# Attention and soft-MoE layer on one core: the slot bias moves into the logit weights, maxima get one rounded part, and GpSimd adds slot pairs for the denominators

**Trace summary.** One profiled execution on the slowest core, in us unless ns is written; L12 is line 12 of the kernel. 1 busy time (PEld: TensorE's weight loads), 2 busy tenths in 40 slices (PEclk: granted clock), 3 DMA queues, 4 the chain that ended last, 5 costly groups with the idle time before them and its releaser, 6 DMA issues. The chain is left out here.

```text
span 1226.2 us, 22921 instructions
## 1 busy us (share of the span) xinstructions
PE 971.0 (79%) x7855; PEld 663.2 (54%) x7872; DVE 878.9 (72%) x1555; ACT 397.0 (32%) x760; POOL 419.7 (34%) x445
## 2 busy tenths in 40 slices
PE   2467776777767777767465799999998999999995
PEld 1356555566556556556353455655665555555552
DVE  6666766676776668676345699999998387777774
ACT  1113333224333323333142133333333343333330
POOL 1433533444453444454131344456766000000000
PEclk9768988998898899899688899999999799999998
DMA  2443345543335554334604411111110000000000
GB/s 68 111 110 86 89 84 118 110 109 101 88 79 99 113 112 100 90 81 100 128 12 118 101 48 45 49 48 46 45 49 24 1 1 9 9 9 9 9 9 18
DMA packets 89253, 80.72 MB, mean 66 GB/s; under 512 B 11152, under 2 KB 65968, under 8 KB 88976
## 3 DMA queue, kind: packets, MB, share of 16 engines
q1 hardware_dynamic: 88368, 79.49, 27.7%
q10 hardware_dynamic: 832, 0.53, 0.3%
HBM read 44.06 MB, written 23.33 MB: 55 GB/s over the span
## 5 line engine op out<-in xcount | busy, mean ns | idle before, releaser
L1044 POOL TENSOR_TENSOR e<-e,rden_d 128x1024 f32<-128x1024 f32 x64 | 125.3, 1958 | 99.5 <-DVE rden_d L1145 99.1
L566 DVE TENSOR_REDUCE mx<-score 128x2 f32<-128x256 f32 x128 | 53.9, 421 | 140.8 <-PE score L773 140.6
L453 ACT ACTIVATE pt<-score 128x768 f32<-128x768 f32 x128 | 103.8, 811 | 132.7 <-PE score L757 132.4
L399 POOL TENSOR_SCALAR_AFFINE_SELECT pt<-pt 128x512 f32<-128x512 f32 x128 | 82.7, 647 | 174.9 <-ACT pt L453 174.5
L757 PE MATMUL score<-qs,ks 128*128 128x128 f16 x768 | 76.3, 246 | 72.0 <-DMA qs<-max_d 66.2
L1374 ACT ACTIVATE ec<-lg_c,sbias 128x512 f32<-128x512 f32 x128 | 88.1, 688 | 121.6 <-PE lg_c L1440 121.6
L388 POOL TENSOR_TENSOR rot<-prod 128x1024 f32<-128x1024 f32 x32 | 75.3, 2353 | 143.7 <-DVE prod L574 143.7
L1254 PE MATMUL xacc<-e,xd 128*128 128x512 f32 x256 | 120.5, 593 | 1.9 <-POOL e L1044 1.1
L1467 PE MATMUL yps<-ec,yt 128*128 128x512 f32 x256 | 116.2, 599 | 5.8 <-DVE ec L1398 5.8
L574 DVE TENSOR_TENSOR prod<-proj,rope 128x512 f32<-128x512 f32 x128 | 84.9, 687 | 42.0 <-PE proj L745 41.6
L1084 ACT ACTIVATE e<-lg 128x1024 f32<-128x1024 f32 x64 | 65.5, 1024 | 136.4 <-PE lg L1238 136.4
(11 more groups left out here) (164 smaller groups left out, 2138.0 us busy)
## 6 DMA issues: line engine op xcount, KB each, us to landing
ks<-rope_d SPq DMA_DIRECT2D x48, 256.0 KB
qs<-rope_d SPq DMA_DIRECT2D x48, 256.0 KB
rope_d<-rh SPq DMA_DIRECT2D x32, 256.0 KB, 2.2
rope_d<-rl SPq DMA_DIRECT2D x32, 256.0 KB, 2.0
xth<-xT2h SPq DMA_DIRECT2D x64, 64.0 KB, 1.8
xtl<-xT2l SPq DMA_DIRECT2D x64, 64.0 KB, 1.9
xd<-xn SPq DMA_DIRECT2D x64, 64.0 KB, 1.9
ks<-content_d SPq DMA_DIRECT2D x48, 64.0 KB
```

The source lines that it names most:

```text
L399: pool.affine_select(out=diag, in_=diag, compare_op=ALU.is_ge, fill=0.0, base=0, pattern=[[0, 4], [1, 128]], channel_multiplier=-1).then_i ...
L453: act.activation(pt[:, (u // 2) % 2, b:b + 2, :], score[:, 0:2, 0:384], ACT.Exp, scale=SCALE).then_inc(exp_done, 1)
L1044: pool.tensor_tensor(w, w, rden[:, r % 2, :].unsqueeze(2) .broadcast_to([128, HALF_E, SLOTS]), ALU.mult).then_inc(scaled, 1)
```

**Starting point.**

| what | value |
|---|---|
| median of 3 runs | 1244.64 us (1244.14 to 1245.61) |
| profiled execution, span of its records | 1226.2 us |
| TensorE (PE) busy | 971.0 us, 79% |
| VectorE (DVE) busy | 878.9 us, 72% |
| GpSimd (POOL) busy | 419.7 us, 34% |
| ScalarE (ACT) busy | 397.0 us, 32% |
| between 745 and 850 us, inside dispatch: PE, DVE, POOL, ACT busy | 104.2, 101.2, 57.8, 34.0 us of 105 |
| first logit matmul of dispatch after attention | about 658 us |

**Task.**

```python
x = x + attention(layernorm(x))            # x: 16 x 256 x 128; 16 heads, causal
x = x + ffn(layernorm(x))

# ffn: 64 experts, 32 slots each, 2048 (expert, slot) columns
logits = (einsum('tzd,ed->tze', x, phi_w) + phi_b).reshape(t, z, 64, 32)
D = softmax(logits, axis=3)                # over the 32 slots of an expert: dispatch
C = softmax(logits, axis=2)                # over the 64 experts of a slot: combine
X_tilde = clip(einsum('tznp,tzd->npd', D, x), -33000.0, 65000.0)
X_tilde = tanh(normalise(X_tilde))         # mean and variance over d
Y_tilde = einsum('npd,ndH->npH', X_tilde, expert_w) + expert_b[:, None, :]
Y = einsum('tznp,npH->tzH', C, Y_tilde)
```

**Patch.** The bias no longer has matmuls of its own. Since a token's values sum to zero, row 0 of the transposed slot weights is subtracted from the other 127 rows, and the bias is the 128th row; the tokens' transpose starts at column 1 and ends with a column of ones. The 127-row copies of row 0 come by a DMA into `prod`, and VectorE subtracts them in attention's last step. The maxima over slots and over experts are no longer split into three parts: their transposes are copied to one fp32r part. GpSimd's splitting of the maxima over experts goes, and so does VectorE's splitting of those over slots. In dispatch GpSimd adds the exponentials of slot s and slot s + 16 of each expert into `pairs`, 512 columns for a tile, after it has scaled the tile before; VectorE sums the 16 pair sums of each expert, directly ahead of the reciprocal of the same tile, between the two reductions of maxima.

```diff
         rot = sb("rot", [128, 2, NS // 2])
-        bias = rot[:, 0, :].bitcast(BF16)
-        shift_raw = rot[0:3 * HALF_E, 1, :]
+        shift_raw = rot[0:ROWS, 1, :]
+        pairs = rot[:, 0, :].rearrange("p (a n s) -> p a n s", a=2, n=HALF_E)
...
         mp = sb("mp", [128, 2, 2, HEADS], F16)
-        x2s, xn2s = sb("x2s", [128, 2, D]), sb("xn2s", [128, 2, D])
+        x2s = sb("x2s", [128, 2, D])
+        xn2s = sb("xn2s", [128, 2, D + 1])
         vp = sb("vp", [128, 2, 2, HEADS * 32 + 32])
...
         rden, outT = sb("rden", [128, T]), sb("outT", [128, T])
+        phi0 = prod[:, 0].rearrange("p c a t -> p (c a t)")
...
                     if isinstance(k, int) and k == BATCH - 1:
-                        sp.dma_start(raw[:, :], phi_t).then_inc(phi_in, 16)
-                        sp.dma_start(braw[:, :],
-                                     phi_b.rearrange("(s c) -> s c", c=NCH)).then_inc(b_in, 16)
+                        sp.dma_start(raw[0:127, :], phi_t[1:128, :]).then_inc(phi_in, 16)
+                        sp.dma_start(raw[127:128, :], phi_b.unsqueeze(0)).then_inc(phi_in, 16)
+                        sp.wait_ge(rope_sum, 2 * BATCH)
+                        sp.dma_start(phi0[0:127, :], phi_t[0:1, :].broadcast_to([127, NS])
+                                     ).then_inc(phi_in, 16)
                         sp.wait_ge(rope_lo, 2 * BATCH)
                         sp.dma_start(shift_raw, c_dshift).then_inc(shift_in, 16)
-                        sp.wait_ge(bias_zero, 1)
-                        for i in range(3):
-                            sp.wait_ge(bpart_ready, i + 1)
-                            sp.dma_start(bias[32 * i:32 * i + 1, :]
-                                         .rearrange("a (s c) -> a s c", c=NCH),
-                                         bpart[:, i, :]).then_inc(bias_in, 16)
                     if prev:
...
                 def step(pair, par, late, prev, cur, nxt, ahead):
                     k = 2 * pair + par
-                    if isinstance(k, int) and k == BATCH - 1:
-                        pool.wait_ge(rope_lo, 2 * BATCH)
-                        pool.wait_ge(rope_hi, 2 * BATCH)
-                        pool.memset(bias, 0.0).then_inc(bias_zero, 1)
...
-                        act.wait_ge(phi_in, 16)
+                        act.wait_ge(phi_ready, 1)
                         act.wait_ge(proj_done, UNITS * BATCH)
                         act.activation(high[:, :], raw[:, :], ACT.Copy).then_inc(high_ready, 1)
...
-                        dve.wait_ge(b_in, 16)
-                        rest = braw
-                        for i in range(3):
-                            dve.tensor_copy(bpart[:, i, :], rest[:, :]).then_inc(bpart_ready, 1)
-                            if i < 2:
-                                dve.wait_ge(bpart_ready, i + 1)
-                                bias_chain.link(dve.tensor_tensor(brest[:, :], rest[:, :],
-                                                                  bpart[:, i, :], ALU.subtract))
-                                rest = brest
+                        dve.wait_ge(phi_in, 48)
+                        dve.tensor_tensor(raw[0:127, :], raw[0:127, :], phi0[0:127, :],
+                                          ALU.subtract).then_inc(phi_ready, 1)
                     if ahead:
...
                             for i in range(2):
-                                ins = pe.transpose(misc[:, 128 * i:128 * i + 128], xn2s[:, i, :],
+                                ins = pe.transpose(misc[:, 128 * i:128 * i + 128], xn2s[:, i, 1:],
                                                    ident[:, :])
...
         xd = [sb(f"xd{i}", [128, D]) for i in range(4)]
-        ones_b = sb("ones_b", [128, 128], BF16)
-        identb = sb("identb_d", [128, 128], BF16)
-        md = sb("md", [128, HALF_E])
-        mdp = sb("mdp", [128, 3, HALF_E], F32R)
-        mdT = sb("mdT", [3 * HALF_E, 2, 128], F32R)
+        md = sb("md", [128, ROWS])
+        mdT = sb("mdT", [ROWS, 2, 128], F32R)
         mc = sb("mc", [128, TILES, SLOTS])
-        mc2, mcm, resc = sb("mc2", [128, SLOTS]), sb("mcm", [128, 2, SLOTS]), sb("resc", [128, SLOTS])
-        mcp = sb("mcp", [128, 3, SLOTS], BF16)
+        mc2, mcm = sb("mc2", [128, SLOTS]), sb("mcm", [128, 2, ROWS])
         e = sb("e", [128, 4, HALF])
         den, rden = sb("den_d", [128, HALF_E]), sb("rden_d", [128, 2, HALF_E])
-        shift = sb("shift", [3 * HALF_E, HALF], F32R)
-        rawc = sb("rawc", [3 * SLOTS, 128])
+        shift = sb("shift", [ROWS, HALF], F32R)
+        rawc = sb("rawc", [ROWS, 128])
...
                                            .broadcast_to([128, HALF_E, SLOTS]),
                                            ALU.mult).then_inc(scaled, 1)
-                    if make == 1:
-                        cmc.start(t)
-                        wait(pool, mcm_ready, t + 1)
-                        wait(pool, mc_ps, t)
-                        wait(pool, mcp_ready, t)
-                        link = cmc.link
-                        settle(pool, passed)
-                        link(pool.tensor_copy(mcp[:, 0, :], mcm[:, r % 2, :]))
-                        link(pool.tensor_tensor(resc[:, :], mcm[:, r % 2, :], mcp[:, 0, :],
-                                                ALU.subtract))
-                        settle(pool, passed)
-                        link(pool.tensor_copy(mcp[:, 1, :], resc[:, :]))
-                        pool.tensor_tensor(mcp[:, 2, :], resc[:, :], mcp[:, 1, :],
-                                           ALU.subtract).then_inc(mcp_ready, 1)
+                    if shifts is not None:
+                        wait(pool, exp_done, u)
+                        wait(pool, den_sum, u - 2)
+                        w = e[:, (r - 1) % 4, :].rearrange("p (n s) -> p n s", s=SLOTS)
+                        pool.tensor_tensor(pairs[:, (r - 1) % 2], w[:, :, 0:SLOTS // 2],
+                                           w[:, :, SLOTS // 2:], ALU.add).then_inc(paired, 1)
                 steps(pool, step)
...
                             act.activation(mcT[:, bass.ds(128 * tile, 128)],
-                                           tp[0:96, 1, 0:64].bitcast(BF16),
+                                           tp[0:ROWS, 1, 0:128],
                                            ACT.Copy).then_inc(mcT_ready, 1)
                 steps(act, step)
-                act.wait_ge(c_in, 48)
+                act.wait_ge(c_in, 32)
                 act.activation(shift_c[:, :], rawc[:, :], ACT.Copy).then_inc(cast, 1)
...
                     def reciprocal():
                         if norm is not None:
+                            wait(dve, paired, u - 1)
+                            wait(dve, den_ready, u - 2)
+                            dve.tensor_reduce(den[:, :], pairs[:, r % 2], AX.X,
+                                              ALU.add).then_inc(den_sum, 1)
                             wait(dve, den_sum, u - 1)
...
                         by_slot = lg[:, b, :].rearrange("p (n s) -> p n s", s=SLOTS)
                         by_expert = lg[:, b, :].rearrange("p (n s) -> p s n", s=SLOTS)
-                        cmd.start(u)
                         wait(dve, lg_done, u + 1)
                         wait(dve, md_ps, u)
-                        wait(dve, md_ready, u)
-                        cmd.link(dve.tensor_reduce(md[:, :], by_slot, AX.X, ALU.max), reciprocal)
-                        cmd.link(dve.tensor_copy(mdp[:, 0, :], md[:, :]))
-                        dve.tensor_tensor(mdp[:, 1, :], md[:, :], mdp[:, 0, :].bitcast(F32),
-                                          ALU.subtract).then_inc(md_ready, 1)
+                        dve.tensor_reduce(md[:, 0:HALF_E], by_slot, AX.X,
+                                          ALU.max).then_inc(md_ready, 1)
+                        reciprocal()
                         mc_t = mc[:, bass.ds(t, 1), :].rearrange("p a s -> p (a s)")
                         if make == 1:
                             wait(dve, mcm_ready, t)
                         dve.tensor_reduce(mc_t if make == 0 else mc2[:, :], by_expert, AX.X,
                                           ALU.max).then_inc(mc_read, 1)
-                    if shifts is not None:
-                        wait(dve, exp_done, u)
-                        wait(dve, den_ready, u - 1)
-                        dve.tensor_reduce(
-                            den[:, :], e[:, (r - 1) % 4, :].rearrange("p (n s) -> p n s", s=SLOTS),
-                            AX.X, ALU.add).then_inc(den_sum, 1)
                     if make == 1:
                         wait(dve, mc_read, u + 1)
-                        wait(dve, mcp_ready, t - 1)
-                        dve.tensor_tensor(mcm[:, b, :], mc2[:, :], mc_t,
+                        wait(dve, mc_ps, t - 1)
+                        dve.tensor_tensor(mcm[:, b, 0:SLOTS], mc2[:, :], mc_t,
                                           ALU.max).then_inc(mcm_ready, 1)
...
```

(85 more changed lines are left out.)

**Forecast.** VectorE and TensorE, full before, would allow under 3.9 us a tile, but a 4.30 us ring through GpSimd would bound dispatch: about 9 us more, plus 2 us in attention's last step, nothing in combine; 1255 us, range 1239 to 1267.

**After the run.** Change in run time: +3.0%.

The changed kernel took 1278.03 us (median of 4 runs, 1275.80 to 1279.63) beside 1245.12 us for the kernel before: ratio 1.030, 95% interval 1.023 to 1.037 (the quotient of the two medians is 1.026). It is slower by 33 us and lies outside the range of 1239 to 1267 us. The profiled execution took 1279.63 us, with a span of 1277.9 us. A launch was 1.7 us longer than its span here, so the profiled execution of the kernel before, with a span of 1226.2 us, was about 17 us faster than the median of its launches: the two traces are 51.7 us apart, the medians 33.

What follows compares the result with a forecast made beforehand.

Steps and rivals of the forecast that it cites:

- the term for attention's last step: Attention's last step: VectorE's subtraction of 2048 columns, up to 2.7 us, behind a second 1 MB load; 2 us added.
- The way to a faster kernel that I named: Dispatch: a pair sum of 0.9 us or less lets the ring run at about 4.04 us; time near 1238 us.
- The ring in dispatch: Dispatch: denominators, reciprocal, GpSimd's scaling, next tile's pair sum, together 4.30 us; 0.12 to 0.16 us more per tile, about 9 us.
- Combine: Combine: the shift matmul changes type and the bias leaves ScalarE's exponential, which does not set the time; no change.

**Why the prediction was wrong.**

**The main cause of the loss of 33 us is two DMAs of 127 rows.** They load the shifted slot weights and the copies of row 0, 1016 KB each, in attention's last step. Each kept only 0.06 of the 16 DMA engines busy, that is one of them, and moved 27 GB/s, so that VectorE stood for 58.5 us waiting for the second, and with it every other compute engine. Traces of both kernels from one chip show that the stretch with these loads grew from 86.8 to 141.7 us. With the loads made in 112 and 15 rows and in 128 rows the wait is gone and the kernel takes 0.995 times the kernel before, instead of 1.030: some 43 us, less than the 55 of the stretch, with intervals that leave 30 to 57. With only the copies of row 0 made in 128 rows, 25.8 us of the wait stay.

**The step that failed** is the term for attention's last step, 2 us for the subtraction of 2048 columns "behind a second 1 MB load". I priced the operation (at most 2.7 us; it took 2.29) and took the load as harmless. Its row count was in the diff, and the kernel before loaded the same weights as 128 rows in 15.8 us. The term measured 55 us. The way to a faster kernel that I named, a pair sum of 0.9 us or less, did not occur either: it took 1.28 us.

**The ring in dispatch was right in kind, and its cost somewhat low.** I forecast 9 us more in dispatch: the denominators, their reciprocal, GpSimd's scaling and then its pair sum for the next tile, added for the next denominators, would close a ring of 4.30 us, where a tile had taken 4.14 to 4.18 us. The trace shows 4.34 us in most tiles and 4.40 us on the mean, against 4.19 us, and dispatch from its third scaling to its last took 14.6 us more. The pair sum was priced at 1.17 us from GpSimd's other additions and took 1.28. The Trainium skill gives, in "GPSIMD Engine Reference", section "Elementwise — side-by-side cycle accounting", 4497 ns for an addition of 2048 fp32 elements, so by estimate 1.12 us for 512. The row says 1.28 us, and the measurement decides.

**What the pair sum costs is more than the loss in dispatch shows.** The other parts of the change, no splitting of the maxima and no bias matmuls among them, let a tile take 3.74 us: that was measured with the loads mended and VectorE summing all the exponentials itself, at 0.962 times the kernel before. The pair sum takes 0.67 us a tile of that back, 41 us in the kernel's time. Had I taken those parts and the pair sum one at a time, I would have seen two thirds of a microsecond given away, not 0.15. Moving the pair sum ahead of the scaling gives back 12 us only, with a tile every 4.25 us: by the timeline the scaling and TensorE's token sums then wait for the exponentials, in a ring of 8.3 us for two tiles.

**A gain that I had not forecast** hides part of the loss. Attention's earlier steps, with the same work, took 416.0 us instead of 433.3 for twelve of them on one chip, with shorter waits for two small DMAs and a granted clock of TensorE of 0.93 instead of 0.90. Its cause is open.

**Combine** was forecast as unchanged. From the last scaling of dispatch to the end it is 278.1 us after and 278.7 before on one chip, so that held, with ScalarE's exponential at 599 ns without the bias instead of 688 ns.

Together, on one chip, the spans of the two traces are 1271.4 and 1224.7 us, 46.7 us apart (the medians of the launches are 41.0 us apart): attention's early steps -17.3, its last ones +54.9, the rest +8.0 us (586.6 against 578.6), the start +1.1. In the rest the trace of before holds three tiles at 5.8 to 6.1 us, some 5 us in all, that no other trace shows.

**What to carry to other kernels.**

Read the row count of each new DMA as closely as the operations: 127 rows instead of 128 turned a load that had landed in 15.8 us into one of 38 us and more, and where an in-order engine waits for it, most of the wait is lost: 55 of 58.5 us with two such loads, 20 of 25.8 us with one. When work is moved to an engine with time to spare, follow its program order around the loop: an idle engine can still close a ring, and turning the order may close another. Price the parts of a change that comes in one piece one by one, as a part that gives much can hide one that takes it back.

**What the runs showed of the hardware.**

Both 127-row loads ran at 27 GB/s with 0.06 of the DMA engines busy; the same bytes in 112 and 15 rows and in 128 rows went, with the loads around them, at 163 to 259 GB/s (stretches of 4 us from 564 to 584 us). Behind a 127-row load the queue's next issue took 22.8 and 38.8 us. A load that copies one DRAM row to 128 partitions was not slow: with it under way, beside others, 263 GB/s were moved. On VectorE an operation with nothing to wait for started up to 0.09 us before the recorded end of the one ahead of it. ScalarE's exponential of 512 columns from PSUM took 688 ns with a bias from SBUF and 599 ns without. The kernel before differed between chips by 2%.
